# An expert's first weights copied to a fixed place, so that a tile's first product comes out turned; six result buffers for eight

**Profiler page.** How to read it: one execution, slowest core, us unless ns; L and a number is a source line. 1 busy time by engine, 2 the same in 40 slices (tenths; PEclk the granted TensorE clock), 3 DMA queues, 4 the chain that set the end, 5 groups by cost and what they waited for, 6 DMA issues and landing times.

```text
span 537.6 us, 7211 instructions
## 1 busy us (share of the span) xinstructions
PE 451.2 (84%) x2138; PEld 353.4 (66%) x2138; DVE 433.4 (81%) x519; ACT 228.5 (42%) x550; POOL 295.1 (55%) x219
## 2 busy tenths in 40 slices
PE   0699987898988999999999988997997808299495
PEld 0588857785566888888788866886886604154152
DVE  4999479969950999869749998798789999929951
ACT  0245556643324555556555525553553411133121
POOL 2220006560532558887888888878887941530560
PEclk9999998999999999999999998999999977779888
DMA  8856517365446539935995499569937967998952
GB/s 297 278 222 191 168 39 232 102 176 138 142 145 211 158 106 251 247 114 164 256 241 168 142 257 246 152 182 263 242 96 224 259 191 268 260 303 280 322 205 76
DMA packets 45790, 107.72 MB, mean 200 GB/s; under 512 B 7031, under 2 KB 23672, under 8 KB 44731
## 3 DMA queue, kind: packets, MB, share of 16 engines
q1 hardware_dynamic: 39035, 89.71, 57.0%
q0 software_dynamic: 6720, 17.58, 11.8%
HBM read 35.95 MB, written 21.76 MB: 107 GB/s over the span
## 4 chain that ended last, share of the span: by engine, by line
PE 49%; DVE 19%; DMA 8%; POOL 8%; issue 7%; ACT 4%; SPq 4%; POOLq 0%; DVEq 0%; ACTq 0%
PE bank_d L933 16%; PE bank_d L942 11%; PE bank_d L1003 5%; DMA w_e<-shared 4%; DVE sco L845 3%; PE q_ps L942 3%; POOL acc L564 3%; PE bank_d L931 2%; POOL routed L568 2%; POOL xs L534 2%; DVE acc L908 2%; DVE kslot L840 2%; PE bank_d L938 2%; DMA xs<-normalised,reads 2%; SPq L458 2%
## 5 line engine op out<-in xcount | busy, mean ns | idle before, releaser
L564 POOL TENSOR_TENSOR acc<-acc,vslots 128x1024 f32<-128x1024 f32 x48 | 115.9, 2414 | 88.1 <-DVE vslots L901 86.7
L933 PE MATMUL bank_d<-w_e,tile_f 128*128 x560 | 145.5, 383 | 0.1
L933 PEld LDWEIGHTS bank_d<-w_e,tile_f 128*128 128x128 f32 x560 | 97.3, 192 | 8.5 <-issue 0.3
L534 POOL DMA_INDIRECT xs<-normalised,reads x70 | 76.7, 1096 | 38.9 <-ACT tile_f L634 16.7
L568 POOL DMA_INDIRECT routed<-ys,writes x70 | 74.9, 1070 | 20.6 <-issue 18.5
L901 DVE TENSOR_TENSOR vslots<-vslots,prb_ps 128x1024 f32<-128x1024 f32 x48 | 57.7, 1210 | 20.0 <-DMA vslots<-v 20.0
L840 DVE TENSOR_TENSOR kslot<-q_ps,kslot 128x1024 f32<-128x1024 f32 x48 | 58.3, 1215 | 1.5 <-DMA kslot<-rows 1.5
L931 PE MATMUL bank_d<-brow,tile_row 128*128 128x256 f32 x140 | 53.5, 382 | 5.8 <-ACT tile_f L644 4.8
L845 DVE TENSOR_REDUCE sco<-kslot 128x64 f32<-128x1024 f32 x48 | 57.4, 1209 | 0.0
L652 ACT ACTIVATE ys<-bank_d,slot_w 128x256 f32<-128x256 f32 x70 | 33.1, 473 | 35.1 <-PE bank_d L933 35.1
L1048 PE MATMUL bank_d<-w_e,cst 128*128 128x512 f32 x32 | 19.6, 697 | 32.9 <-DMA w_e<-shared 32.9
(11 more groups left out here) (138 smaller groups left out, 923.4 us busy)
## 6 DMA issues: line engine op xcount, KB each, us to landing
kslot<-rows SPq DMA_DIRECT2D x24, 448.0 KB
vslots<-v SPq DMA_DIRECT2D x24, 448.0 KB
rows<-in_x SPq DMA_DIRECT2D x16, 512.0 KB, 9.0
w_e<-routed SPq DMA_DIRECT2D x8, 1024.0 KB, 7.7
normalised<-rows SPq DMA_DIRECT2D x8, 512.0 KB, 3.0
w_e<-shared SPq DMA_DIRECT2D x8, 512.0 KB, 8.6
out_x<-w_e SPq DMA_DIRECT2D x8, 512.0 KB, 4.7
kslot<-rows SPq DMA_DIRECT2D x8, 504.0 KB
```

Of the source, the lines that this page charges most:

```text
L534: pool.indirect_dma_start(xs[:, m % XR, :], None, xn_dram, bass.IndirectOffsetOnAxis(ap=reads[:, m:m + 1], axis=0), bounds_check=NT * P - ...
L564: pool.tensor_tensor(dst, dst, src, ALU.add).then_inc(pv_added, 1)
L933: mm = pe.matmul(o, left(c), right(c), start=False, stop=c == CH - 1)
```

**Starting point.**

| | before |
|---|---|
| median of 3 runs | 541.34 us (540.49 to 541.7) |
| the profiled execution | 539.52 us, span 537.6 us |
| PE (TensorE matmul) busy | 451.2 us, 84% |
| PEld (TensorE weight load) busy | 353.4 us, 66% |
| DVE (VectorE) busy | 433.4 us, 81% |
| ACT (ScalarE) busy | 228.5 us, 42% |
| POOL (GpSimd) busy | 295.1 us, 55% |
| chain that ended last | PE 49%, DVE 19%, DMA 8%, POOL 8%, issue 7%, ACT 4%, SPq 4% |

**Task.**

```
xn = layernorm(x)                                  # no scale, no shift
s  = attention(xn)      # 16 heads of 16; a token sees 10 earlier ones: distance 0, 1, 2, 4, ..., 256
sh = gelu(xn @ sw1 + sb1) @ sw2 + sb2              # shared expert
top 2 of 7 logits (xn @ gate_w.T + expert_bias), softmax over the two -> combine
h  = gelu(einsum('td,edh->eth', xn, rw1) + rb1)    # routed experts, 256 -> 256 -> 256
routed = einsum('te,etd->td', combine, h @ rw2 + rb2)
out = x + s * silu(sh + routed)
```

**Modification.** In the place of `th`, ScalarE gets a stage `wcopy`: it copies the bias and the first weights of the tile's expert to one of two fixed places (`tile_b`, `tile_w`). `up` takes the copied weights as the stationary operand and the turned rows as the moving one, in four 128-column matmuls, so that the hidden rows come out with the hidden index on the partitions; the first bias is no longer a matmul but is added by the Gelu, which is done in two halves. `dn` follows `up` directly, one round earlier than before. The buffers `ys` fall from 8 to 6, and `yput` comes 4 rounds after `tx` in place of 5.

```diff
@@ -64,9 +64,9 @@
 BANKS = 5
-YR = 8
+YR = 6
 INV = 8
-YLAG = 5
+YLAG = 4
 VLAG = 2
@@ -117,7 +117,7 @@
-COST = dict(v=2, q=2, mix=0.5, proj=2, shup=1.7, shdn=2, tx=0.25, up=1, th=0.25, dn=1, yput=0, gsum=2.5)
+COST = dict(v=2, q=2, mix=0.5, proj=2, shup=1.7, shdn=2, tx=0.25, up=1, wcopy=0, dn=1, yput=0, gsum=2.5)
 def weave(main, fill):
@@ -139,14 +139,12 @@
             out.append(("yput", i - YLAG))
-        if 0 <= i - 3 < RT:
-            out.append(("dn", i - 3))
         if 0 <= i - 2 < RT:
-            out.append(("th", i - 2))
+            out.append(("dn", i - 2))
         if 0 <= i - 1 < RT:
...
         if i < RT:
-            out.append(("tx", i))
+            out += [("tx", i), ("wcopy", i)]
     return out
@@ -266,7 +264,7 @@
     return {s: n for n, s in enumerate(x for x in PLAN if x[0] in kinds)}
-FILLS = counted(("txn", "rcount", "k", "v", "mix", "proj", "shup", "shdn", "tx", "up", "th", "dn", "gsum"))
+FILLS = counted(("txn", "rcount", "k", "v", "mix", "proj", "shup", "shdn", "tx", "up", "dn", "gsum"))
 def dve_adds(b, i):
@@ -276,7 +274,7 @@
-def build(nc, x, w_qkv, w_proj, bias_rows, expert_bias, w1, w2, sb1, consts, out, xn_dram, routed_dram, shared_dram):
+def build(nc, x, w_qkv, w_proj, bias_rows, expert_bias, w1, w2, b1, consts, out, xn_dram, routed_dram, shared_dram):
     x_b = x.rearrange("b (t p) c -> b p t c", p=P)
@@ -306,8 +304,8 @@
         cst = sb("cst", [P, NCONST])
-        bs1 = sb("bs1", [P, CH])
         ebias = sb("ebias", [P, E])
+        eb1, tile_b = sb("eb1", [P, E + 1, CH]), sb("tile_b", [P, 2, CH])
         brow = sb("brow", [P, WIDE], F32R)
@@ -321,7 +319,7 @@
         mixt = sb("mixt", [P, CH, T])
-        tile_f = sb("tile_f", [P, 3, 2, C])
+        tile_f = sb("tile_f", [P, 4, 2, C])
         ys = sb("ys", [P, YR, C])
@@ -337,7 +335,9 @@
         tile_row = sb("tile_row", [P, RT], F32R)
-        xs_t, hr, hr_t = (tile_f[:, i] for i in range(3))
+
+        xs_t, hr_t = tile_f[:, 0], tile_f[:, 2]
+        tile_w = [tile_f[:, i].rearrange("p c n -> p (c n)") for i in (1, 3)]
         hs = tile_f[:, 0:2].rearrange("p a b n -> p a (b n)")
@@ -383,6 +383,7 @@
         zeroed = sem("zeroed")
+        w_copied = sem("w_copied")
         xn_out = [sem(f"xn_out{i}") for i in range(B)]
@@ -448,7 +449,7 @@
                 load_x(b)
-            sp.dma_start(bs1[:], sb1).then_inc(small_in, 16)
+            sp.dma_start(eb1[:], b1).then_inc(small_in, 16)
             sp.dma_start(ebias[:], expert_bias.rearrange("(a e) -> a e", a=1).to_broadcast([P, E])).then_inc(small_in, 16)
@@ -572,6 +573,8 @@
         def _(act):
+            experts = {}
+
             for stage in PLAN:
@@ -609,7 +612,7 @@
                         act.wait_ge(small_in, 32)
-                    act.activation(hs[:, i], src[:], ACT.Gelu, bias=bs1[:, i:i + 1]).then_inc(free, 1)
+                    act.activation(hs[:, i], src[:], ACT.Gelu, bias=eb1[:, SHARED, i:i + 1]).then_inc(free, 1)
                 if kind == "shdn":
@@ -632,16 +635,27 @@
                     act.activation(xs_t[:, m % 2], src[:, 0:C], ACT.Copy).then_inc(free, 1)
+                if kind == "wcopy":
+                    m = a[0]
+                    if m == 0:
+                        act.wait_ge(experts_in, 32)
+                        act.wait_ge(tiles_made, 1)
+                    if m < 2:
+                        act.wait_ge(sh_out[0], 16 * B)
+                    if m % PACK == 0:
+                        packed = act.value_load(tile_ei[0:1, m // PACK:m // PACK + 1], min_val=0, max_val=8 ** PACK - 1)
+                        for i in range(PACK):
+                            experts[m + i] = act.snap((packed >> (3 * i)) & 7)
+                    act.activation(tile_b[:, m % 2], eb1[:, bass.ds(experts[m], 1), :].rearrange("p a c -> p (a c)"), ACT.Copy)
+                    act.activation(tile_w[m % 2], w1_e[:, bass.ds(experts[m], 1)].rearrange("p a c n -> p (a c n)"), ACT.Copy)\
+                        .then_inc(w_copied, 1)
                 if kind == "up":
...
                     src, free = full(act, stage)
-                    act.activation(hr[:, m % 2], src[:, 0:C], ACT.Gelu).then_inc(free, 1)
-                if kind == "th":
-                    m = a[0]
-                    src, free = full(act, stage)
-                    if m < 2:
-                        act.wait_ge(sh_out[0], 16 * B)
-                    act.activation(hr_t[:, m % 2], src[:, 0:C], ACT.Copy).then_inc(free, 1)
+                    for c in range(CH):
+                        ins = act.activation(hr_t[:, m % 2, c * P:(c + 1) * P], src[:, c * P:(c + 1) * P], ACT.Gelu,
+                                             bias=tile_b[:, m % 2, c:c + 1])
+                    ins.then_inc(free, 1)
                 if kind == "dn":
@@ -1048,23 +1062,19 @@
                     pe.matmul(dst[:], ident, sh[:, j * T:(j + 1) * T], start=False, stop=True).then_inc(fullsem, 1)
-                if kind == "th":
-                    m = a[0]
-                    drained(pe, ("up", m))
-                    dst, fullsem = take(stage)
-                    for c in range(CH):
-                        mm = pe.transpose(dst[:, c * P:(c + 1) * P], hr[:, m % 2, c * P:(c + 1) * P], ident)
-                    mm.then_inc(fullsem, 1)
                 if kind == "up":
...
                     drained(pe, ("tx", m))
+                    pe.wait_ge(w_copied, m + 1)
                     dst, fullsem = take(stage)
-                    tokens(dst[:, 0:C], lambda c: xs_t[:, m % 2, c * P:(c + 1) * P],
-                           lambda c: w1_e[:, bass.ds(experts[m], 1), c, :].rearrange("p a n -> p (a n)"),
-                           tile_row[:, m:m + 1].to_broadcast([P, P]), brow[:, 0:C]).then_inc(fullsem, 1)
+                    for i in range(CH):
+                        for c in range(CH):
+                            mm = pe.matmul(dst[:, i * P:(i + 1) * P], tile_w[m % 2][:, c * C + i * P:c * C + (i + 1) * P],
+                                           xs_t[:, m % 2, c * P:(c + 1) * P], start=c == 0, stop=c == CH - 1)
+                    mm.then_inc(fullsem, 1)
                 if kind == "dn":
                     m = a[0]
-                    drained(pe, ("th", m))
+                    drained(pe, ("up", m))
                     dst, fullsem = take(stage)
@@ -1080,14 +1090,14 @@
         x=L0_attn_x, w_proj=L0_attn_W_proj, expert_bias=L0_ffn_expert_bias).items()}
-    a["sb1"] = np.asarray(L0_ffn_sb1).reshape(-1, P).T
+    a["b1"] = np.concatenate([np.asarray(L0_ffn_rb1), np.asarray(L0_ffn_sb1)[None]]).reshape(E + 1, CH, P).transpose(2, 0, 1)
     a["w1"] = np.concatenate([np.asarray(L0_ffn_rw1), np.asarray(L0_ffn_sw1)[None]])
...
     bias = np.zeros((BIAS_ROWS, WIDE), np.float32)
-    bias[0:E, 0:2 * C] = bias[E:2 * E, 0:2 * C] = np.concatenate([np.asarray(L0_ffn_rb1), np.asarray(L0_ffn_rb2)], axis=1)
+    bias[0:E, C:2 * C] = bias[E:2 * E, C:2 * C] = np.asarray(L0_ffn_rb2)
     bias[2 * E:2 * E + 2, 0:2 * C] = np.concatenate([np.asarray(L0_attn_b_proj), np.asarray(L0_ffn_sb2)])[None]
```

**Effect.** Change in run time: +1.2%.

| | before | after |
|---|---|---|
| median of 6 runs | 540.91 us (537.14 to 543.2) | 545.75 us (544.67 to 548.79) |
| ratio | | 1.0124 (95% interval 1.0086 to 1.0161) |
| the profiled execution | 539.52 us, span 537.6 us | 545.57 us, span 543.8 us |
| PE busy | 451.2 us | 448.2 us |
| ACT busy | 228.5 us | 269.7 us |

By the ratio the kernel is slower by 1.24%, 6.7 us: little, but clear of the interval. The two medians of the table lie 4.8 us apart, less than the 6 us over which the runs before are spread. TensorE has one turn less per tile and is hardly less busy, and ScalarE has 41 us more. ScalarE writes the last tile's rows 10.7 us later, but the last scatter starts only 6.3 us later, and the span grows by 6.2 us; from the last scatter to the end it is 103 us in both.

The account below looks back on a forecast made before the run. The prediction took TensorE, VectorE and GpSimd as loaded nearly alike from 180 to 420 us; a ScalarE loop (0 to +4 us) and the result-buffer ring (3 to 8 us) summed to +6 us, 547 us, between 532 and 564.

Parts of the forecast that it names:

- TensorE saves at most 15 us over 70 tiles: TensorE's tile work: dropping the turn of the hidden rows takes a tile from some 2.4 to 2.2 us.
- ScalarE's new work sits in a loop of about 2.7 us that paces the tiles, 0 to +4 us: Tile stages: first product 1.1, Gelus 0.55, eviction 0.3, copies 0.75, against TensorE's 2.4; dense work hides perhaps two thirds.
- The price: The cost set on the ScalarE loop in the stretch bound by TensorE: 0 to +4 us.
- The ring of result buffers matters more, 3 to 8 us: ScalarE's result writes need GpSimd within four rounds, before six; about 5 us less in one or two of five sequences.
- The idle VectorE on which the term rested: Support for the ring's cost: VectorE busy only 9.15 of 20 us from 260 to 280 us, put down to late values.
- VectorE, TensorE and GpSimd are loaded nearly alike: From 180 to 420 us; whatever makes TensorE later at a sequence's end delays the next values and queries, and so VectorE.
- two terms: The ScalarE loop, 0 to +4 us, and the ring of result buffers, 3 to 8 us; sum given as +6 us.
- Two prices of ScalarE: Per tile on ScalarE: 597 ns for a 512-column copy, 0.55 us for two Gelus of 128 columns.

**Why the prediction was right in direction and size, and wrong about the term.**

The main cause of the measured outcome: one round of the tile stages went from 2.4 to 3.02 us where no dense work stood between tiles, since the second product now waits for the Gelus of the first one (0.63 us) with only the turn of the next rows (0.22 us) between the two products. TensorE waited 28.6 us there, where it had waited 4.8 us for evicted hidden rows before. With the second product put one round later, and nothing else of the change undone, the kernel took 541.71 us, 1.0028 (0.9998 to 1.0058) of the kernel before, where the change stood at 1.0124.

**"TensorE saves at most 15 us over 70 tiles": the work yes, the time no.** A turned first product took 0.91 us, eight instructions of 0.114, against 0.98 with its bias matmul, and a pair of turns of 0.22 us fell away. The forecast had 1.07 for the old product and 0.14 for the turns, read from the starts of instructions that overlap; the two errors cancel in the sum. With the second product later and 68 of 70 copies left out, a tile took 2.15 us where nothing hindered it, in place of 2.4 (2.2 was forecast), some 18 us over 70 tiles (70 x 0.25). In the changed kernel this time turned into waiting: TensorE's waits before the second product, 28.6 us, are more than the saving.

**"ScalarE's new work sits in a loop of about 2.7 us that paces the tiles, 0 to +4 us": a loop paces them, but another.** The forecast ran it through the copies (first product, Gelus, eviction, copies). That loop exists and takes 2.80 us; it showed when the second product was moved a round later. The one that bound is shorter in stages and longer in time: first product, Gelus, second product, 3.02 us. With 68 of 70 copies left out and ScalarE back at 227.4 us busy, the kernel still took 1.0092 of the time before, so ScalarE's added work is not the main cause. The step that failed is the search for loops: it followed the new stage and did not follow the stage that the change took away, which had been the distance between the Gelu and the second product. The price failed with it: with both loops opened the loss was gone whole (1.0000), so the loops make up all of it, and not at most 4 of 6 us.

**"The ring of result buffers matters more, 3 to 8 us": wrong.** The arithmetic of the ring (a buffer needed back after four rounds, not six) was right, but in the changed kernel ScalarE never waited for a scatter: GpSimd was off the chain altogether. Even where a ring is reached it cost nothing that shows. The kernel before with six buffers and the scatter one round earlier, five rounds in place of six, took 0.9995 of its time (0.9968 to 1.0022), with 37.4 us of waiting on ScalarE. In the kernel with both loops open, eight buffers for six took the wait for scatters from 76.1 to 2.1 us and the time only from 1.0000 to 0.9985; TensorE waited 15.1 us for gathered rows instead. So the wait moved: where GpSimd is itself the last to come, a stage that doesn't wait for its scatters waits for its gathers a little later. The idle VectorE on which the term rested (9.15 of 20 us busy from 260 to 280 us) had stood 10.7 us waiting for the transfer of shifted values; that GpSimd's lateness was behind it was not shown.

**"VectorE, TensorE and GpSimd are loaded nearly alike": near enough, and it is why no gain was to be had.** From 180 to 420 us of the kernel before, TensorE, VectorE and GpSimd were busy 95%, 87% and 82% of the time, and GpSimd stood some 0.3 us more before most gathers and scatters. With the second product later and the copies left out both loops were open, and the time came back to that of before (1.0000), not below. Eight buffers on top gave 0.9985 (0.9948 to 1.0021). Leaving 31 of 70 gathers out then took it to 0.9678: GpSimd's 1.0 us per gather or scatter, 0.3 us between them and 2.4 us per sum were the next limit, with hardly anything between it and the kernel before.

So +6 us came from two terms, one too small and one that was not there. They made up for each other, which is luck; the total of 547 us against 545.75 is no proof of the sum. The middles of the two ranges, 2 and 5.5 us, add up to 7.5 besides, not 6.

Two prices of ScalarE were too low: a Gelu of 128 columns with a bias took 364 ns, not 276, and the copy 636, not 597. The Trainium skill's page "ScalarE: Activation LUTs", section "Rules for kernel authors", gives about 0.3 us for an activation with a pointer as its bias and 0.83 ns per element; by it the Gelu is 0.41 us, an estimate from the page, nearer to the trace than the slope through two larger activations that the forecast used. Of two such Gelus in a row the first counts only 0.26 us, since they overlap.

The Trainium skill's page "Perfetto Trace Analysis", section "Optimizing Scalar/DVE Operations", says that splitting instructions may help where ScalarE is not saturated and yet makes other engines wait. Here the Gelu was split, but only the second half signals, and the pair takes 0.63 us where one of 256 columns without a bias took 0.38 (383 ns): no run here split it with a signal for each half.

**What to carry to other kernels.**

When a change takes a stage out of a skewed pipeline, list for every pair of stages how much of the in-order engine's work lies between a product and its reader, before and after; the stage that leaves may have been the distance that hid a latency. Add up each closed loop (product, eviction, next reader, next product) and compare the longest with the engine's own work per round: here 3.02 us against 2.15. An engine can have work to spare, as ScalarE had at 50% busy, and still close the loop that paces the rest. And find the engine that would limit next before a gain is booked: here freeing TensorE by a tenth of its tile work was worth nothing that shows, since GpSimd stood right behind it.

**What the runs showed of the hardware that was not expected.**

- In the changed kernel the instructions of float32 matmuls with 128 columns, each with weights of its own, came every 0.114 us (0.91 us for 8), although one weight load alone shows 191 ns: in this stretch the loads overlapped both each other and the matmuls. Those of 256 columns came every 0.216 us (0.86 for 4), so that halving the columns and doubling the loads cost TensorE 0.05 us per product.
- A copy of 128 x 2 numbers on ScalarE took 212 ns (mean of 70 in the changed kernel), a third of the 636 ns of the 128 x 512 copy beside it.
- In the kernel with both loops open and six buffers TensorE's granted clock was low after it had stood waiting. It was 0.85 of full speed from 260 to 300 us, a mean between its two levels of 1.2 and 2.4 GHz: 0.51 from 260 to 265 us, after a wait of 5.30 us for ScalarE, and 0.50 from 270 to 275 us, after one of 4.11 us. The eight matmul instructions of a first product took 2.08 us there in place of 1.16. The changed kernel, whose longest wait for ScalarE was 2.0 us, had 1.00 from 180 to 440 us. What the lower clock cost in all was not measured.
